# Conditioned residual block: low-rank weights made at the end of GpSimd's step, one step ahead, with the gates loaded at the step's beginning

## The edit

`load_gates(s)` is issued at the beginning of SyncE's step s, after the load of x and before `spread`, where it stood at the end of the step. `modulate_low_rank` goes from the middle of GpSimd's step s+1 (for pair s) to the end of step s, behind both `modulate` calls. `w_down` and `w_up` get a second buffer, chosen by the pair's parity, and their writer now waits for the readers of two pairs before.

```diff
--- before.py
+++ after.py
@@ -140,8 +140,8 @@
         w_mod = [sb(f"w_mod{n}", [P, NB, KC, F]) for n in range(LAYERS)]
         down_row = sb("down_row", [P, NB, 2, HID])
         up_row = sb("up_row", [P, 2, F])
-        w_down = sb("w_down", [P, NB, KC, HID])
-        w_up = sb("w_up", [P, F])
+        w_down = sb("w_down", [P, 2, NB, KC, HID])
+        w_up = sb("w_up", [P, 2, F])
 
         raw = diag[:, :, :, :].rearrange("p a g c -> p (a g c)")
         raw_w = raw[:, 0:1536].rearrange("p (l k f) -> p l k f", l=LAYERS, k=KC)
@@ -383,6 +383,8 @@
             def body(s, stages):
                 if "X" in stages:
                     load_x(following(following(s)))
+                if "B" in stages:
+                    load_gates(s)
                 if "P" in stages:
                     spread(following(s))
                 if s.i == 0:
@@ -393,7 +395,6 @@
                     for t in range(CH):
                         sp.dma_start(o_t[:, :, t].rearrange("p k x g -> p k (x g)"),
                                      o_rows[32 * t:32 * t + D].rearrange("p h x g -> p h (x g)")).then_inc(ld_o, 16)
-                    load_gates(s)
                 if "C" in stages:
                     c = preceding(s)
                     first, ready = c.i * T, 2 * (c.i + 1)
@@ -485,27 +486,24 @@
                 pool.wait_ge(ld_gate, 32 * (c.i + 1))
                 if c.i == 0:
                     pool.wait_ge(ld_up, 16 * NB)
-                wait(pool, c6_mm, 2 * c.i)
+                wait(pool, c6_mm, 2 * (c.i - 1))
                 for b in range(NB):
                     gam = down_row[:, b, 0, :].unsqueeze(1).to_broadcast([P, KC, HID])
-                    pool.tensor_tensor(w_down[:, b], down_sb[:, :, :], gam, ALU.mult).then_inc(gate_mul_p, 1)
-                pool.tensor_tensor(w_up[:, :], up_rows[:, :], up_row[:, 0, :], ALU.mult).then_inc(gate_mul_p, 1)
+                    pool.tensor_tensor(w_down[:, c.par, b], down_sb[:, :, :], gam, ALU.mult).then_inc(gate_mul_p, 1)
+                pool.tensor_tensor(w_up[:, c.par, :], up_rows[:, :], up_row[:, 0, :], ALU.mult).then_inc(gate_mul_p, 1)
                 pool.wait_ge(gate_mul_p, 3 * (c.i + 1))
                 for b in range(NB):
                     beta = down_row[:, b, 1, :].unsqueeze(1).to_broadcast([P, KC, HID])
-                    mul = pool.tensor_tensor(w_down[:, b], w_down[:, b], beta, ALU.add)
+                    mul = pool.tensor_tensor(w_down[:, c.par, b], w_down[:, c.par, b], beta, ALU.add)
                 mul.then_inc(gate_mul, 1)
-                pool.tensor_tensor(w_up[:, :], w_up[:, :], up_row[:, 1, :], ALU.add).then_inc(gate_mul, 1)
+                pool.tensor_tensor(w_up[:, c.par, :], w_up[:, c.par, :], up_row[:, 1, :], ALU.add).then_inc(gate_mul, 1)
 
             def body(s, stages):
-                c = preceding(s)
                 if "B" in stages:
                     normalise(s, 0)
                     normalise(s, 1)
                 if "P" in stages:
                     residue(following(s))
-                if "C" in stages:
-                    modulate_low_rank(c)
                 if "B" in stages:
                     normalise(s, 2)
                     normalise(s, 3)
@@ -517,6 +515,7 @@
                     modulate(1, s, 0, wo_done)
                     wait(pool, c2_mm, 2 * s.i)
                     modulate(2, s, 8, w1_done)
+                    modulate_low_rank(s)
                 if s.i == 0:
 
                     pool.wait_ge(ld_u, 64)
@@ -1066,7 +1065,7 @@
                 pe.wait_ge(gate_mul, 2 * (c.i + 1))
                 for k in range(KC):
                     for b in range(NB):
-                        last = mm(rest_banks(c)[HID * b:HID * (b + 1), 1, 0:N], w_down[:, b, k, :],
+                        last = mm(rest_banks(c)[HID * b:HID * (b + 1), 1, 0:N], w_down[:, c.par, b, k, :],
                                   x2[:, k, N * b:N * (b + 1)], start=(k == 0), stop=(k == KC - 1))
                 last.then_inc(c3_mm, 1)
                 for k in range(KC):
@@ -1093,7 +1092,7 @@
 
             def rows_out(c):
 
-                for src, w, ends_here in ((act2, w_up, False), (y3, v_rows, True)):
+                for src, w, ends_here in ((act2, w_up[:, c.par, :], False), (y3, v_rows, True)):
                     for q in range(2):
                         for b in (1, 0):
                             r = slice(HID * b, HID * (b + 1))
```

## What the kernel has to compute

```python
x = x + L0(x, cond)      # modulated linear, attention over 16 heads per token, modulated linear
x = x + L1(x, cond)      # modulated linear, demodulated, bias, clip

def L2(h, cond):         # the low rank layer
    dg, db = cond @ down_gamma, cond @ down_beta
    ug, ub = cond @ up_gamma, cond @ up_beta
    w_down = down_project[None] * dg[:, None, :] + db[:, None, :]
    act = relu(einsum('bsd,bdh->bsh', h, w_down))
    w_up = up_project[None] * ug[:, None, :] + ub[:, None, :]
    return einsum('bsh,bhd->bsd', act, w_up) + h
x = x + L2(x, cond)

x = x + L3(x, cond)      # linear, its weights of rank 30 decoded from cond
```

## The kernel as it stood

| | before |
|---|---|
| device time, median of 2 runs | 355.27 us (351.41 to 359.14) |
| time of the profiled execution | 352.8 us |
| its span | 351.1 us |
| granted TensorE clock, mean | 0.885 |
| busy: TensorE matmul | 278.1 us (79%) |
| busy: VectorE | 240.8 us (69%) |
| busy: ScalarE | 197.4 us (56%) |
| busy: GpSimd | 139.3 us (40%) |
| chain that ended last | DVE 33%, PE 20%, SP queue 13%, DMA 11%, issue 11%, ACT 7%, POOL 4% |

### Its profile

One profiled execution on the slowest core, in us unless ns is written; L12 is line 12 of the kernel. 1 busy time (PEld: TensorE's weight loads), 2 busy tenths in 40 slices (PEclk: granted clock), 3 DMA queues, 4 the chain that ended last, 5 costly groups with the idle time before them and its releaser, 6 DMA issues.

```text
span 351.1 us, 9361 instructions
## 1 busy us (share of the span) xinstructions
PE 278.1 (79%) x3981; PEld 219.8 (63%) x3981; DVE 240.8 (69%) x356; ACT 197.4 (56%) x278; POOL 139.3 (40%) x133
## 2 busy tenths in 40 slices
PE   3949584476898989898989798989889796868664
PEld 2826572365585868586858675877678566645442
DVE  0234677852499869996998699869977986781130
ACT  2414266613386776767577757784878385782021
POOL 8220404607724147513751465156524551433030
PEclk9999955556999899989998999899989987898898
DMA  5998966997974289957984798579858937102501
GB/s 169 383 226 190 237 137 174 214 202 112 218 188 133 25 198 207 220 102 200 215 218 83 197 231 221 73 202 238 210 88 219 241 102 135 37 0 29 132 6 60
DMA packets 61984, 56.81 MB, mean 162 GB/s; under 512 B 26760, under 2 KB 47160, under 8 KB 61814
## 3 DMA queue, kind: packets, MB, share of 16 engines
q1 hardware_dynamic: 61686, 55.99, 67.8%
q0 software_dynamic: 256, 0.22, 0.2%
HBM read 17.79 MB, written 8.92 MB: 76 GB/s over the span
## 4 chain that ended last, share of the span: by engine, by line
DVE 33%; PE 20%; SPq 13%; DMA 11%; issue 11%; ACT 7%; POOL 4%; ACTq 0%; POOLq 0%; DVEq 0%
PE psum L1049 9%; DMA o_t<-o_rows 9%; SPq L289 6%; ACT diag L595 5%; DVE y L789 5%; DVE w_mod L707 4%; DVE x L782 4%; DVE z L745 4%; SPq L394 4%; DVE row_max L742 3%; DVE o_rows L774 3%; PE psum L1019 3%; SPq L361 3%; DVE x L791 2%; DMA gram<-part_l 2%
## 5 line engine op out<-in xcount | busy, mean ns | idle before, releaser
L595 ACT ACTIVATE diag<-z_t 32x512 f32<-32x512 f32 x128 | 89.0, 695 | 22.3 <-DVE z_t L762 19.8
L467 POOL TENSOR_TENSOR z<-z,row_inv 128x512 f32<-128x512 f32 x32 | 35.7, 1117 | 118.1 <-DVE row_inv L755 118.1
L1003 PE MATMUL psum<-gram 98*32 98x32 bf16 x2048 | 61.1, 308 | 9.4 <-DMA gram<-part_l 3.6
L1003 PEld LDWEIGHTS psum<-gram 98*32 98x32 bf16 x2048 | 58.8, 219 | 14.7 <-issue 11.0
L584 ACT ACTIVATE z<-z 128x512 f32<-128x512 f32 x32 | 24.9, 778 | 65.1 <-DVE z L745 64.8
L1019 PE MATMUL psum<-diag,keys_v 128*16 128x128 f32 x1024 | 37.2, 293 | 20.5 <-ACT diag L595 20.5
L1019 PEld LDWEIGHTS psum<-diag,keys_v 128*16 128x16 f32 x1024 | 28.7, 113 | 29.6 <-ACT diag L595 20.2
L981 PE MATMUL psum<-x_t,w_mod 128*128 128x256 f32 x128 | 42.9, 509 | 0.0
L1049 PE MATMUL psum<-o_t,w_mod 128*128 128x256 f32 x128 | 32.6, 412 | 12.0 <-DMA o_t<-o_rows 10.8
L782 DVE SCALAR_TENSOR_TENSOR x<-psum,table_c,x_res 128x256 f32<-128x256 f32 x32 | 21.9, 729 | 25.5 <-PE psum L1049 24.6
L774 DVE COPY o_rows<-psum 128x512 f32<-128x512 f32 x32 | 35.2, 1101 | 5.8 <-PE psum L1019 5.3
(11 more groups left out here) (112 smaller groups left out, 372.6 us busy)
## 6 DMA issues: line engine op xcount, KB each, us to landing
gram<-part_h SPq DMA_DIRECT2D x48, 256.0 KB, 5.5
gram<-part_m SPq DMA_DIRECT2D x32, 256.0 KB, 6.9
x_in<-in_x_dram SPq DMA_DIRECT2D x8, 512.0 KB, 10.4
gram<-part_l SPq DMA_DIRECT2D x16, 256.0 KB, 6.9
keys_dram<-keys SPq DMA_DIRECT2D x32, 128.0 KB, 6.5
keys_v<-keys_dram SPq DMA_DIRECT2D x8, 512.0 KB, 3.4
o_t<-o_rows SPq DMA_DIRECT2D x32, 128.0 KB, 4.2
out_dram<-out_sb SPq DMA_DIRECT2D x8, 512.0 KB, 9.2
```

What stands on the lines that cost most here:

```text
L467: pool.tensor_tensor(z[:, b], z[:, b], row_inv[:, b, :].unsqueeze(2).to_broadcast([P, GC, 32]), ALU.mult).then_inc(norm_done, 1)
L595: act.activation(diag[r, b, :, r], z_t[r, b], ACT.Copy).then_inc(diag_done, 1)
L1003: last = mm(psum[32 * q:32 * q + 32, SC + n % 2, 32 * g:32 * g + 32], left[:, :, q * G + grp], right[:, :, q * G + grp], start=True, stop= ...
```

## On the chip

The kernel now needs 9.1% more time.

| | before | after |
|---|---|---|
| device time, median | 351.28 us (348.83 to 359.14, 10 runs) | 381.57 us (380.63 to 387.61, 11 runs) |
| ratio after / before | | 1.0915 (95% interval 1.0866 to 1.0965) |
| span of the profiled execution | 351.1 us | 382.7 us |
| granted TensorE clock, mean | 0.885 | 0.864 |
| VectorE waiting for project_o (page: x <- psum) | 24.6 us | 47.4 us |

The kernel became 9% slower. The medians are over all executions and the ratios over the fast ones alone, as some executions of the same kernel run some per cent longer than the rest.

The account below looks back on a forecast made before the run. Middle steps of about 34 us were taken as bound by VectorE, attention's second half and o_t's DMA. Gains of 3 us over six steps, 4 and 1 made 8 us off about 352: some 345, held back to 346 us (339 to 354).

Parts of the forecast that it names:

- The step on the clip: First clip of y on VectorE, middle steps: moving GpSimd's low-rank work away returns 2 to 2.8 us, some 0.9 us passed on.
- The step on the scalings: VectorE's four scalings of w_mod (3.00 us), ahead of the last o_rows evacuation: meeting the moved low-rank work loses 0.4 us.
- The way to the other side: Scalings of w_mod and evacuation after them stretch 2 us in seven steps, about 363 us; 0.08 for over 2% slower.
- The single wait: VectorE's one wait of 6.5 us on a normalisation, taken to be in the last attention step: 4 us gained.
- the drain: End of the kernel: the pair's weights are ready early, worth about 1 us.

## Review

### Why the prediction was wrong

The prediction was 346 us, slightly faster; the kernel took 381.57 us, 1.0915 of before. In the mean middle step three things made it slower: o_t, which project_o reads, landed 1.3 us later, project_o itself took 2.4 us longer on a lower clock, and the stretch with VectorE's scalings of `w_mod` took 2.3 us longer. Against them stood a gain of 0.6 us where GpSimd's work had been.

**The main cause.** GpSimd's low-rank work went to where VectorE scales `w_mod` while TensorE streams the scores of the next pair, and the gates' loads left their place behind o_t to the large transfers of out and x. Both delay project_o (the product of o_t with the output weights), and while TensorE waited longer for o_t its clock fell. Neither part explains it alone: with only the gates' loads moved the kernel became 3.5% slower (363.68 us, interval 2.9 to 4.0%), with only the low-rank work moved 4.4% (interval 1.4 to 7.4%, median 370.12 us), with both 9.15%. With TensorE's scores merely held until the scalings were done, the kernel with both parts took 359.03 us, 1.0185 of before: 7.3 of the 9.15 points were gone, by scalings of 2.3 us in place of 4.5 and by a clock that was up again for project_o in all five middle steps (3.72 us each). The scores had cost the kernel before something as well, and the same wait was not tried there, so these points do not divide what the change cost.

**The step on the clip.** The prediction took the first clip of y (2.32 us against 0.42 us for the second) to be slow because of GpSimd's low-rank work, counted 2 to 2.8 us on VectorE for moving it, and let 0.9 us of it pass on to the later part of the step. The clip beside that work took 2.03 to 4.20 us, 2.8 us on average; with the work gone it took 1.74 to 1.89 us, so 1 us came and not 2 to 2.8, and 0.6 us were passed on. The rest of its length has another cause. In the first step of the kernel before that has it, with no low-rank work beside it, the clip took 1.85 us already; in the last attention step, with neither TensorE's scores nor GpSimd at work beside it, 0.39 us; and once, in the kernel after with the later transfers held until o_t had landed, it had a normalisation of GpSimd beside it but no scores, and took 0.76 us. TensorE's scores of chunk 3 and ScalarE's evacuation of y always run together beside the slow clip, so no run separates these two there. Both were overlooked, and the engine whose work was about to move got the whole blame.

**The step on the scalings.** The loss at the four scalings of `w_mod` was put at 0.4 us; the stretch with them grew by 2.3 us on average. They stand beside the scores as well. With neither beside them they take 1.13 us, beside GpSimd 2.3, beside the scores 2.5 to 3.0 (which the prediction took for their own length), beside both 4.5 to 4.8. The way to the other side that the prediction named, these scalings stretching by 2 us, was nearly the right size, though it too had GpSimd as the only cause; its 363 us fell short of the measured time because the transfers and the clock were not in it.

The Trainium skill, in "SBUF — State Buffer", section "Who interferes with whom", says that VectorE and GpSimd share a pair of ports that one instruction holds to its end. The trace agrees on the pair: the scalings took 2.3 us beside GpSimd against 1.13 us without it. The same section says "PE and ACT never wait on anyone." Here the measurement says otherwise, for ScalarE's evacuation of x_t took 1.02 us with the scores held and 3.90 us beside them, and the measurement decides.

**What was not seen: the order of the transfers.** The prediction had no term for the move of the gates' loads. They had kept the store of out and the load of x, 512 KB each, 1.9 and 2.7 us behind the last of o_t's four issues. With these directly behind it, o_t's last transfer on the chain took 5.7 to 6.6 us in the middle steps in place of 5.0 to 5.2; with them held back until o_t had landed, it took 4.8 to 5.0 us there. The Trainium skill says in "DMA: Bandwidth & Descriptors", section "Two DMAs through the same engine are not ordered", that within one queue of one DMA engine descriptors start in order, and that an earlier one need not have finished writing when a later one completes. The slower landing of o_t fits such an overlap, but no run here shows the order of single descriptors. In the first step the loads now stand ahead of the copies for the next pair's gram, and the first project_o began up to 3.9 us later (96.64 in place of 92.75 us).

**What was not seen: the clock.** The prediction had no term for it. In one middle step project_o went from 3.73 to 6.66 us with the same 16 instructions: TensorE had been idle for 6.0 us in place of 1.5, and the granted clock was 0.55 in place of 1.00; over the five middle steps it took 5.4 to 6.7 us. Before the change the lower clock had fallen on the product for the next pair's keys ahead of it (5.41 us at a granted clock of 0.68), and TensorE still had 1.5 us to wait for o_t behind it. With 8 products that nobody reads put into the idle time, project_o took 3.6 to 3.7 us again, o_t as late as ever, and the kernel 372.15 us: 3.4 of the 9.15 points are the clock. How the rest divides between transfers and scalings is not settled to the microsecond, since each changes how long TensorE is idle; in steps with 2.4 to 2.9 us of idle time the clock was sometimes up and sometimes not.

**The single wait and the drain.** The wait of 6.5 us for a normalisation, of which 4 us were counted as gain, is 6.4 us after the change. It does not lie in the last attention step, where the prediction put it, but in the second step, at 87.66 us: there the normalisation stands behind GpSimd's products for the decoder (80.68 to 86.62 us), ahead of which GpSimd had waited for the load of ybias. No low-rank work stood before it. The drain, put at 1 us less, became longer: from the first issue of the last o_t to the end of the span 30.4 us (320.70 to 351.1) grew to 33.0 us (349.70 to 382.7), with project_o at 6.78 us in place of 5.41. A slip in the sum weighs little beside these: 352 less 8 is 344, and not 345.

### What to carry to other kernels

Before a slow instruction is charged to one neighbour, list every engine at work in its window, and find a window where one of them is missing: the same clip in the first step that has it, in this very trace, 1.85 us with no low-rank work beside it, would have shown how little there was to gain. A small transfer in a queue can be what keeps a large one away from a transfer on the critical path, so ask of every moved transfer what will stand in its place. And where TensorE waits for a transfer on the chain, a delay of 1.3 us can come with 2.4 us more through its clock: look at how long it will be idle, and at what it had been doing just before.

### What the runs showed of the hardware

A stream of 128 small score products on TensorE (98x32 bf16, 3.7 us) slows the other compute engines beside it: ScalarE's evacuation of 128x1024 from PSUM went from 1.02 to 3.90 us and GpSimd's product of 128x256 from 0.77 to 3.12 us, with VectorE at work beside both in either case, and VectorE's four scalings of 128x256 went from 1.13 to 2.5 us or more, with GpSimd idle in either case. The scalings have no operand in PSUM, so PSUM alone cannot be what they share, and the DMA engines were nearly idle meanwhile (a busy share of 0.03 from 199.87 to 205.37 us of the kernel after). What it is stays open. Every execution here was recorded by the profiler, so a stall through the recording of so many small instructions is not excluded either.
